# A transformer layer on one core: order of the first transfers, products of ones, and first calls of the engines

**Trace summary.** The page is one execution under the profiler, slowest core; times in us unless marked ns, Lnnn a source line. Parts: engine busy times, 40 slices in busy tenths (PEclk is TensorE's granted clock), DMA queues, the critical chain, the costliest instruction groups (busy, mean ns, idle before and its releaser), DMA issues.

```text
span 763.0 us, 31633 instructions
## 1 busy us (share of the span) xinstructions
PE 730.9 (96%) x11855; PEld 591.5 (78%) x11855; DVE 536.4 (70%) x1398; ACT 529.1 (69%) x1943; POOL 528.3 (69%) x857
## 2 busy tenths in 40 slices
PE   7999999999999999999999999999999997888994
PEld 5777888888888888888888888888888886666563
DVE  2667777777777777777777777777777777555663
ACT  2367777777777777787777777777777775664452
POOL 3466677777777777777777777777777666554554
PEclk9999999999999999999999999999999999999997
DMA  6000111111110000000000000000000000325330
GB/s 241 9 10 9 31 37 38 39 37 37 38 38 18 17 25 25 16 19 23 25 24 24 24 10 17 17 16 18 17 17 9 11 10 17 90 81 194 107 111 19
DMA packets 24563, 29.86 MB, mean 39 GB/s; under 512 B 3416, under 2 KB 20700, under 8 KB 24416
## 3 DMA queue, kind: packets, MB, share of 16 engines
q1 hardware_dynamic: 20912, 19.66, 8.4%
q0 software_dynamic: 2784, 6.56, 2.5%
q10 hardware_dynamic: 720, 1.63, 0.6%
HBM read 16.82 MB, written 11.47 MB: 37 GB/s over the span
## 4 chain that ended last, share of the span: by engine, by line
PE 88%; issue 4%; POOL 2%; DVE 2%; DMA 2%; ACT 1%; SPq 0%; POOLq 0%; ACTq 0%; DVEq 0%
PE P L307 9%; PE P L363 8%; PE P L322 8%; PE P L287 7%; PE P L297 7%; PE P L349 5%; PE P L335 5%; PE P L239 5%; PE P L222 5%; PE P L381 4%; PE P L254 4%; PE P L428 3%; POOL out L1094 2%; PE P L262 2%; PE P L389 2%
## 5 line engine op out<-in xcount | busy, mean ns | idle before, releaser
L891 ACT ACTIVATE PX<-P,mx 128x128 f32<-128x128 f32 x512 | 183.5, 411 | 53.7 <-DVE mx L603 53.7
L1061 POOL TENSOR_TENSOR PX<-PX,mx 128x512 f32<-128x512 f32 x128 | 131.9, 1039 | 111.9 <-DVE mx L608 111.6
L891 ACT ACTIVATION_READ_ACCUMULATOR PX<-P,mx 128x1 f32 x512 | 128.9, 252 | 0.0
L542 DVE TENSOR_REDUCE nmf<-P 128x4 f32<-128x512 f32 x128 | 81.4, 678 | 12.8 <-PE P L222 12.8
L603 DVE TENSOR_REDUCE mx<-P 128x4 f32<-128x512 f32 x128 | 81.9, 682 | 11.0 <-PE P L322 11.0
L855 ACT ACTIVATE PS<-P 128x512 f32<-128x512 f32 x128 | 69.6, 612 | 22.6 <-PE P L243 22.6
L1056 POOL TENSOR_TENSOR rq<-rq,tq 128x1024 f32<-128x1024 f32 x32 | 75.5, 2361 | 5.0 <-DVE rq L567 5.0
L900 ACT ACTIVATE PT<-P 128x512 f32<-128x512 f32 x128 | 69.3, 595 | 11.8 <-PE P L335 9.4
L1051 POOL TENSOR_TENSOR rk<-rk,tk 128x1024 f32<-128x1024 f32 x32 | 75.9, 2373 | 1.7 <-DVE tk L567 0.6
L523 DVE SCALAR_TENSOR_TENSOR KM<-P,c 128x512 f32<-128x512 f32 x32 | 24.0, 750 | 65.3 <-ACT qT L842 65.3
L307 PE MATMUL P<-cT,wq 128*128 128x128 f32 x512 | 69.2, 285 | 0.0
(11 more groups left out here) (155 smaller groups left out, 1825.0 us busy)
## 6 DMA issues: line engine op xcount, KB each, us to landing
xrow<-z_xs SPq DMA_DIRECT2D x39, 136.0 KB
ew<-in_ew SPq DMA_DIRECT2D x9, 384.0 KB, 3.9
z_xs<-c SPq DMA_DIRECT2D x8, 408.0 KB
x<-in_x SPq DMA_DIRECT2D x32, 64.0 KB, 3.0
cxT<-in_ctxT SPq DMA_DIRECT2D x31, 64.0 KB, 2.0
z_xs<-c SPq DMA_DIRECT2D x8, 136.0 KB, 3.3
out<-yst,xrow POOLq DMA_INDIRECT x39
wk<-in_wk SPq DMA_DIRECT2D x1, 512.0 KB, 6.9
```

The source lines that it names most:

```text
L542: dve.tensor_reduce(nmf[b % 2][:, 0, r, :], v3(bank(f"s{r}")), AX.X, ALU.max, negate=True).then_inc(S["v_bm"][r], 1)
L891: t = act.activation(PX[(4 * b + r) % 6][:, c, :], p[:, c * 128:c * 128 + 128], ACT.Exp, bias=m[:, 0, r, c:c + 1], scale=1.0, accum_out=m[ ...
L1061: pool.tensor_tensor(X[:, :, :], X[:, :, :], mx[b % 3][:, 2, r, :].rearrange("p (h a) -> p h a", a=1).to_broadcast([128, 4, 128]), ALU.mul ...
```

**Old kernel.**

| what | value |
|---|---|
| time, median of 3 runs (lowest to highest) | 761.42 us (760.47 to 762.94) |
| the profiled execution: its own time, its span | 765.12 us, 763.0 us |
| TensorE busy over the span | 730.9 us (96%) |
| VectorE, ScalarE, GpSimd busy | 536.4, 529.1, 528.3 us (70%, 69%, 69%) |
| mean granted TensorE clock | 0.993 of full speed |
| the chain of work that ended last, by engine | PE 88%, issue 4%, POOL 2%, DVE 2%, DMA 2%, ACT 1% |

**Reference program.**

```python
x = x + attn(layernorm(x), w_in, b_in, w_out, b_out)         # 16 heads of 8; attn itself returns input + attention
x = x + xattn(layernorm(x), ctx, ctx, wq, wk, wv, wo)        # 16 heads of 64, rotary q and k, window of 32 back
x = x + ffn(layernorm(x), up, gate, down, router, shared...) # best of 8 experts per token, plus a shared expert
```

**Change tried.** Three things change. Of the 241 products of ones 84 stay. The transfers of the start are issued in another order, and four of SyncE's wait for an earlier transfer to land before they are issued. The calls that periods 0 to 6 made in the loop's order are written out ahead of the loop on each engine, in an order of their own; `first` records them, and `batch` then leaves them out of the loop. In the loop itself `next_cx` moves ahead of the last `next_r`. The matmuls of the batches themselves are the same.

```diff
-WARM = {('a', 0): 36, ('qkv', 0): 8, ('v1', 0): 17, ('s0', 0): 51, ('nmt', 0): 40, ('st0', 0): 9, ('oT', 0): 13,
-        ('ln', 0): 10, ('qO', 0): 8, ('ds0', 0): 10, ('oT', 1): 28, ('ln', 1): 11}
+WARM = {('a', 0): 36, ('s0', 0): 21, ('nmt', 0): 12, ('cnt', 1): 15}
...
+            first(a_tr, 0)
+            first(a_qkv, 0)
+            first(r_k, 0, 0)
+            first(b_s, 0)
+            first(c_v, 0, 1)
+            first(r_k, 1, 0)
+            first(a_tr, 1)
+            first(b_nm, 0)
+            first(a_qkv, 1)
+            first(b_st, 0)
+            first(r_k, 0, 1)
+            first(b_pv, 0)
+            first(c_v, 0, 0)
+            first(b_oT, 0)
+            first(b_cn, 0)
+            first(b_x1, 0)
+            first(b_s, 1)
...
+            first(d_s, 1)
+            first(b_pv, 2)
+            first(d_wo, 0)
+            first(b_oT, 2)
+            first(r_k, 3, 0)
+            first(b_cn, 2)
             for s in range(PERIODS):
                 batch(c_v, s - 4, 1)
...
+            first(a_stats, 0)
+            first(a_km, 0)
+            first(a_v, 0)
+            first(r_k1, 0)
+            first(a_stats, 1)
+            first(a_stats, 2)
+            first(b_max, 0, 2)
+            first(b_max, 0, 1)
+            first(b_max, 0, 3)
+            first(b_max, 0, 0)
...
             act.dma_start(c1[:, :], A["c1"]).then_inc(S["d_c1"], 16)
             act.dma_start(cxT[0][:, :], A["ctxT"][0]).then_inc(S["d_cx"][0], 16)
-            act.dma_start(cb[:, :], A["cb"]).then_inc(S["d_cb"], 16)
-            act.dma_start(tab[:, :, :, :].rearrange("p w e t -> p (w e t)"), A["tab"]).then_inc(S["d_tab"], 16)
-            act.dma_start(c2[:, :], A["c2"]).then_inc(S["d_c2"], 16)
             act.wait_ge(S["p_init"], 2)
             act.activation(warm[:, :], nhalf[:, :], ACT.Exp)
+            act.dma_start(tab[:, :, :, :].rearrange("p w e t -> p (w e t)"), A["tab"]).then_inc(S["d_tab"], 16)
+            act.dma_start(cb[:, :], A["cb"]).then_inc(S["d_cb"], 16)
+            first(a_norm, 0)
+            first(a_aT, 0)
+            first(a_q, 0)
+            first(c_v, 0, 1)
...
             load_x(0)
             load_x(1)
             sp.dma_start(wk[:, :, :, :].rearrange("p e c n -> p (e c n)"), A["wk"]).then_inc(S["d_wk"], 16)
             load_cx(1)
             load_x(2)
+            sp.wait_ge(S["d_x"][0], 16)
             sp.dma_start(wvT[:, :, :].rearrange("p t n -> p (t n)"), A["wvT"]).then_inc(S["d_wv"], 16)
+            sp.wait_ge(S["d_wk"], 16)
+            load_cx(2)
+            sp.dma_start(c2[:, :], A["c2"]).then_inc(S["d_c2"], 16)
             sp.dma_start(wq[:, :, :, :].rearrange("p e c n -> p (e c n)"), A["wq"]).then_inc(S["d_wq"], 16)
-            load_cx(2)
+            sp.wait_ge(S["d_wv"], 16)
             sp.dma_start(woT[:, :, :].rearrange("p t n -> p (t n)"), A["woT"]).then_inc(S["d_wo"], 16)
...
```

More of the change, by code:

```diff
@@ L446, in x_dn @@
                           stop=True).then_inc(S["t_xy"], 1)
+            first(a_tr, 0)
[15 more added lines that the diff above has]
+            first(b_s, 1)
+            first(r_k, 1, 1)
+            first(a_tr, 2)
+            first(c_v, 1, 1)
+            first(b_ln, 0)
+            first(r_q, 0, 0)
+            first(b_nm, 1)
+            first(r_q, 0, 1)
+            first(b_st, 1)
+            first(a_qkv, 2)
+            first(c_v, 1, 0)
+            first(b_pv, 1)
+            first(d_s, 0)
+            first(b_oT, 1)
+            first(b_cn, 1)
+            first(r_k, 2, 0)
+            first(b_x1, 1)
+            first(c_v, 2, 1)
+            first(b_s, 2)
+            first(r_k, 2, 1)
+            first(a_tr, 3)
+            first(d_t, 0, 0)
+            first(b_ln, 1)
+            first(d_t, 0, 1)
+            first(r_q, 1, 1)
+            first(b_nm, 2)
+            first(r_q, 1, 0)
+            first(d_pv, 0, 1)
+            first(b_st, 2)
+            first(d_pv, 0, 0)
+            first(c_v, 2, 0)
+            first(a_qkv, 3)
+            first(d_s, 1)
[4 more added lines that the diff above has]
+            first(b_cn, 2)
             for s in range(PERIODS):
@@ L756, in x_y @@
                                   ALU.add).then_inc(S["v_xy"], 1)
+            first(a_stats, 0)
[8 more added lines that the diff above has]
+            first(b_max, 0, 0)
+            first(r_k1, 1)
+            first(a_km, 1)
+            first(a_stats, 3)
+            first(a_v, 1)
+            first(r_k3, 0)
+            first(b_cn, 0)
+            first(b_x1, 0)
+            first(b_max, 1, 1)
+            first(b_max, 1, 0)
+            first(b_max, 1, 3)
+            first(b_max, 1, 2)
+            first(r_k3, 1)
+            first(r_q1, 0)
+            first(r_q3, 0)
+            first(a_stats, 4)
+            first(a_v, 2)
+            first(a_km, 2)
+            first(d_max, 0, 0)
+            first(d_max, 0, 2)
+            first(b_cn, 1)
+            first(a_stats, 5)
+            first(d_max, 0, 1)
+            first(d_max, 0, 3)
+            first(d_ri, 0, 0)
+            first(d_ri, 0, 2)
+            first(r_k1, 2)
+            first(d_ri, 0, 1)
+            first(b_x1, 1)
+            first(b_max, 2, 1)
+            first(d_ri, 0, 3)
+            first(b_max, 2, 2)
+            first(b_max, 2, 0)
+            first(b_max, 2, 3)
+            first(r_k3, 2)
+            first(r_q3, 1)
+            first(r_q1, 1)
+            first(d_ox, 0, 0)
+            first(d_ox, 0, 1)
+            first(a_v, 3)
+            first(d_max, 1, 0)
+            first(d_max, 1, 2)
+            first(a_km, 3)
             for s in range(PERIODS):
@@ L945, in _ @@
             act.dma_start(cxT[0][:, :], A["ctxT"][0]).then_inc(S["d_cx"][0], 16)
-            act.dma_start(cb[:, :], A["cb"]).then_inc(S["d_cb"], 16)
-            act.dma_start(tab[:, :, :, :].rearrange("p w e t -> p (w e t)"), A["tab"]).then_inc(S["d_tab"], 16)
-            act.dma_start(c2[:, :], A["c2"]).then_inc(S["d_c2"], 16)
             act.wait_ge(S["p_init"], 2)
             act.activation(warm[:, :], nhalf[:, :], ACT.Exp)
+            act.dma_start(tab[:, :, :, :].rearrange("p w e t -> p (w e t)"), A["tab"]).then_inc(S["d_tab"], 16)
[4 more added lines that the diff above has]
+            first(c_v, 0, 1)
+            first(a_norm, 1)
+            first(a_aT, 1)
+            first(b_nmT, 0)
+            first(a_q, 1)
+            first(b_ps, 0, 2)
+            first(b_ps, 0, 0)
+            first(b_ps, 0, 1)
+            first(b_ps, 0, 3)
+            first(b_oT, 0)
+            first(a_norm, 2)
+            first(c_v, 0, 0)
+            first(b_cnT, 0)
+            first(b_ln, 0)
+            first(b_cT, 0)
+            first(a_aT, 2)
+            first(c_v, 1, 1)
+            first(b_nmT, 1)
+            first(b_ps, 1, 0)
+            first(b_ps, 1, 1)
+            first(b_ps, 1, 3)
+            first(b_ps, 1, 2)
+            first(a_norm, 3)
+            first(a_q, 2)
+            first(b_oT, 1)
+            first(c_v, 1, 0)
+            first(d_exp, 0, 0)
+            first(d_exp, 0, 2)
+            first(b_cnT, 1)
+            first(d_exp, 0, 1)
+            first(d_exp, 0, 3)
+            first(c_v, 2, 1)
+            first(a_aT, 3)
+            first(b_ln, 1)
             for s in range(PERIODS):
@@ L1112, in _ @@
             t.then_inc(S["p_init"], 1)
+            first(a_rstd, 0)
+            first(a_rstd, 1)
+            first(a_xab, 0)
+            first(b_nm, 0)
+            first(a_rstd, 2)
+            first(r_ka, 0)
+            first(a_xab, 1)
+            first(a_xab, 2)
+            first(b_rstd, 0)
+            first(a_rstd, 3)
+            first(b_nm, 1)
+            first(r_ka, 1)
+            first(r_qa, 0)
+            first(a_rstd, 4)
+            first(d_pn, 0, 0)
+            first(d_pn, 0, 2)
+            first(d_pn, 0, 1)
+            first(b_rstd, 1)
+            first(d_pn, 0, 3)
+            first(b_nm, 2)
+            first(r_qa, 1)
+            first(a_xab, 3)
+            first(a_rstd, 5)
+            first(a_xab, 4)
+            first(r_ka, 2)
+            first(d_pn, 1, 0)
+            first(e_rstd, 0)
+            first(d_pn, 1, 1)
+            first(d_pn, 1, 2)
+            first(b_rstd, 2)
+            first(d_pn, 1, 3)
+            first(b_nm, 3)
+            first(r_qa, 2)
+            first(a_rstd, 6)
+            first(f_acc, 0)
+            first(r_ka, 3)
+            first(d_pn, 2, 0)
+            first(e_rstd, 1)
+            first(d_pn, 2, 1)
+            first(d_pn, 2, 2)
+            first(b_rstd, 3)
             for s in range(PERIODS):
@@ L1212, in _ @@
             load_cx(3)
+            first(next_x, 0)
+            first(next_cx, 0)
+            first(next_x, 1)
+            first(next_x, 2)
+            first(next_cx, 1)
+            first(next_cx, 2)
+            first(next_x, 3)
+            first(next_x, 4)
+            first(next_cx, 3)
+            first(next_cx, 4)
+            first(next_x, 5)
+            first(next_cx, 5)
```

(2 more changed lines are left out.)

**After the run.** The edit hardly moved the run time (-0.42%).

The changed kernel takes 758.08 us (median of 6 runs, 757.06 to 758.86) against 761.27 us before (6 runs, 759.99 to 762.94): a ratio of 0.9958, 95% interval 0.9946 to 0.9970, or 3.2 us.

A forecast was written before the change was run, and what follows sets the result against it. TensorE was taken to bound the kernel; gains of about 7, 2 and 1 us in the stretches up to the three transposes gave 761.4 - 10 = 751.4 us, between 747 and 757.5 us.

The forecast's parts named there:

- TensorE bounds the steady loop, and time saved in the ramp reaches the end: Steady loop: TensorE busy 5.00 of 5.00 us, other engines have slack; time saved while the pipeline fills should reach the end.
- The cut removes 10.5 us of TensorE's time, most of it gain: Up to the third transpose at 68.00 us: products of ones took 16.94 us; removing 10.5 us, not all of it gain.
- The first transpose near 23 us instead of 29.74: First transpose of the normalised self-attention output: about 7 us earlier, the first attention chain starting about 6 us earlier.
- Two and one microseconds more, from the first to the second and from the second to the third transpose: Next two stretches: about 2 and 1 us gained, second transpose near 39 instead of 48.18 us, third near 58 instead of 68.00.
- wvT off the path: Start: TensorE's wait for the wvT transfer, 9.44 us on the chain, no longer precedes batch 0's scores, now ahead of the values.
- The way to end slower, a fall of the granted clock: Early stretches: without products TensorE idles, its clock falls; some 30 us of matmuls at half speed add 15 us, about 766; slower 3%.

**Why the prediction was wrong.**

The main cause first. The forecast counted most of TensorE's removed time as gain, and the removed products of ones (matmuls whose results are never read) had stood for the most part in waits that stayed. From the first scores to the first transpose of the normalised self-attention output it took 13.2 us before with 62 of them in between, and 13.4 us after with 12. The gain of 3.2 us was won ahead of the first scores, which start at 13.21 us instead of 16.52.

That gain needs the written-out order and the cut of the products together. Apart, both made the kernel slower: the order alone took 762.84 us (ratio 1.0019), the cut alone 763.60 us (1.0040); the two together, with the old transfers, took 757.32 us (0.9960, against 0.9958 for the whole change). The order takes the first scores from behind the first values, for which TensorE waited 1.90 us for the value weights wvT, until 12.65 us. With the order alone the scores start at 12.4 us. But the old products then stand inside the chain from the scores to the first transpose, 79 of them, and make it 16.4 us long; only with the cut is it 13.0 to 13.4 us. For the cut alone the cause is shown in part. Its trace has the granted clock at the lower level from about 9 to 15 and from 22 to 26 us, and of the 1.7 us that 30 products fewer ahead of the scores should give, 1.6 us went into slower matmuls (the first values 2.04 us instead of 1.10, the 21 products left 1.94 us instead of 1.2). The scores stand at 16.28 us there. No trace has the products cut alone at the full clock, and 11 of this kernel's 12 executions had a mean granted clock of 0.990 or less, against 6 of 23 of the kernel before; how much of the loss is the clock stays open.

- **TensorE bounds the steady loop, and time saved in the ramp reaches the end.** This held in the main: the third transpose came 3.4 us earlier, the last of the 32 batches' 2.7 us earlier, and the time fell by 3.2 us. With the old transfers they came 4.8 and 4.5 us earlier and the time fell by 3.4 us.
- **The cut removes 10.5 us of TensorE's time, most of it gain.** This step failed. The products fell from 16.94 to 7.80 us, 9.1 us; the 21 ahead of the scores ran at the lower clock and took 2.45 us. Cut alone, in the old order, they gave back nothing: between the first and the third transpose, where the clock stood at 1.00, it took 38.2 us with 15 of them as with 67. In place of the products, between 8 and 66 us, TensorE waited for other engines: 2.0 us for GpSimd's corrected maxima and 1.9 us for ScalarE's copy of the head outputs. What a removed product is worth depends on the order: put back into the changed kernel, all 157 cost 6.0 us.
- **The first transpose near 23 us instead of 29.74.** This step failed too. It stands at 26.63 us, so 3.1 us were won and not 7. Of the 3.6 us missed, 2.7 lie at the first scores, which were to start 6 us earlier, near 10.5 us, and start at 13.2: the transfer of the k weights, wk, must land and its product run first, and 21 products stand ahead of them. With eight products of ones put back ahead of the first q, k and v, in a trace whose clock stayed at 1.00, they still start at 12.0 us. From the start of wk's product to the scores it took 2.57 us there and 4.22 us after, so the low clock cost about 1.65 us of this in the trace of the change. The rest is that the chain behind the scores (maxima on VectorE, four small steps on GpSimd, exponentials on ScalarE) kept its 13.2 to 13.4 us and did not shrink.
- **Two and one microseconds more, from the first to the second and from the second to the third transpose.** The first stretch became 1.95 us shorter and the second 1.70 us longer, in all 0.25 us. About 1.1 us of both is one k product that now stands behind the second transpose instead of ahead of it. From the first to the third transpose it took 38.0 to 38.3 us in six of the eight kernels, with 15 or with 67 products of ones between the two, and 40.1 us only with the new order and all products. So 52 products fewer did not shorten this stretch; its chain in the changed kernel passes through other engines, as through the 2.91 us of exponentials that ScalarE makes before it copies the second output for TensorE.
- **wvT off the path.** It left the chain of waits as forecast (9.4 us from issue to landing before, 8.0 us after). The new transfers alone gave 0.9999 of the time: the first values no longer waited for wvT but came no earlier (12.76 against 12.65 us). wk took 7.3 us to land in that run instead of 6.9, and the clock fell, so wk's product and the 17 products behind it took 2.04 and 2.02 us instead of 1.13 and 1.11. The Trainium skill says on its page DMA: Bandwidth & Descriptors, section Issuing engines are not separate DMA queues, that transfers issued from several engines run on the same 16 DMA engines and interleave. By that a new order of issue shifts waiting from one transfer to another; the traces agree, with wvT faster and wk slower to land, and a DMA share of 0.96 between 10 and 15 us after the change and 0.91 before.
- **The way to end slower, a fall of the granted clock.** It happened, at a small price for the whole change. From about 7 to 14 us the clock stood at 0.50, the lower of its two levels, after TensorE had done 0.49 us between 4 and 5 us, none between 5 and 6, and 0.39 us between 6 and 7. In the trace with the eight products put back it stayed at 1.00 and the first transpose came 1.6 us earlier. The forecast of 15 us had counted 30 us at that level; it was 7. The Trainium skill says on its page TensorE: Matmul & The Clock Gate, section What's actually happening, that the low level is the default and that activity releases it; the trace agrees, with 0.98 between 14 and 15 us and 1.00 from there, after TensorE had been busy from 9 to 14 us.

**What to carry to other kernels.**

Filler work on the busiest engine is worth what the wait behind it is worth, which may be nothing: ask of each piece what its engine would wait for without it, and look for the chain of the other engines that passes the same place. When a ramp holds the same time between two marks with the filler and without it (here 38 us), less filler between them gains nothing; here the end moved with the start of the chain. A new order and the filler tuned for the old one belong together: test each alone before either is judged, since two changes that each cost time may gain together. And where filler is taken out, look at the granted clock of every execution before the time is put down to the order of the work: here the cut alone had a lower clock in most of its executions.

**What the runs showed of the hardware that was not expected.**

The fall of the granted clock near 7 us was not decided by the kernel's products alone. It showed in the profiled executions of four kernels, among them two that have the eight products ahead of the first q, k and v, and not in those of three others; in the four the 36 products at the start ran in 3.48 to 3.55 us, in the three in 3.71 to 4.02 us. The eighth, the cut alone, had 4.02 us at the start, fell later, near 9 us, and then once more after a stretch of 2 us with 0.22 us of work. Six executions of the changed kernel had a mean clock between 0.988 and 0.994, so one profiled execution tells of itself alone.

The mean clock of an execution goes with its time. Executions with 0.992 or more were shorter in the mean than those with 0.990 or less in all eight kernels: by 1.4 to 2.8 us in the seven others, and by 0.3 us in the changed kernel. In the cut alone, with the 2.8 us, only one of 12 executions reached 0.992. These are means over whole executions, and they don't say where the clock fell.

The row of the granted clock has 1.00 for the first 4 us in every trace, yet the 36 products there took 0.097 to 0.112 us each, about twice the 0.056 us of the run of 51 later in the kernel before. Why is not shown.
